# A gated linear-attention layer on eight cores: when rows are prepared, which engine scales outputs, how the decays are loaded

## The edit

- Rows: one preparation in each leaf, with one more in leaf 0 of chunk 0 and in leaf 5 of chunks 5 to 9 (`TWO_AT`). The boundary waits only for the rows that are due by then. The copy of the keys of the next chunk (`keys_by_leaf`), its key products and, in chunk 1, its first gram products have places of their own.
- Outputs: in chunks 13 and 14 GpSimd multiplies the outputs of the chunk before by their decays, at leaf 3, where VectorE did so at leaf 5; the factor 1/SCALE moves into the constant matrix of the norm.
- Decays: SyncE issues four transfers of a quarter each, once the first write `u` of the chunk is formed, instead of one transfer once the state of the chunk before has been scaled. In chunks with outputs the third part of the state is scaled at leaf 7 and not at leaf 6.
- `gc` and `gx` move to another place in SBUF, and ScalarE's wait in chunk 0 for the stores of the projections moves from leaf 4 to leaf 7.

```diff
-    sb("unused2", [P, pair_at[-1] * (P - Y)])
+    gc, gx = sb("gc", [P, 2, GROUPS * CHUNK]), sb("gx", [P, HG, 2 * CHUNK])
+    sb("unused2", [P, pair_at[-1] * (P - Y) - 2 * GROUPS * CHUNK - 2 * HG * CHUNK])
     cols = sb("cols", [P, 2, 3, P])
...
     kt = [sb(f"kt{i}", [P, LEAVES, P]) for i in two]
     wd = [sb(f"wd{i}", [P, LEAVES, P]) for i in two]
 
     pd, bs = sb("pd", [P, GROUPS, CHUNK, HG]), sb("bs", [P, GROUPS, P])
-    gc, gx = sb("gc", [P, 2, GROUPS * CHUNK]), sb("gx", [P, HG, 2 * CHUNK])
+    sb("unused4", [P, 2 * GROUPS * CHUNK + 2 * HG * CHUNK])
...
-    LATE, CARRIED = 5, 5
+    LATE, CARRIED = 5, 3
     STATE_AT = ({1: 0, 3: 2}, {1: 1, 3: 3})
     BASE = (B6, CT, PK[1], GB)
     HALVES = (range(0, 2), range(2, 4))
...
-    AHEAD, FIRST = LEAVES - 1, 1
+    FIRST = 1
+    TWO_AT = (0,) + tuple(LEAVES * c + 5 for c in range(5, 10))
+
+    def prepared_by(m):
+
+        return min(FIRST + m + sum(i < m for i in TWO_AT), STEPS)
 
     def prepared_in(m):
 
-        lo, hi = (min(FIRST + 2 * i, AHEAD + i) for i in (m, m + 1))
-        return range(lo, min(hi, STEPS))
+        return range(prepared_by(m), prepared_by(m + 1))
 
 
     SUMS, TERNARY, GATE = 1, 3, 4
 
         if c == 0:
             return {0: (0, range(1, LEAVES // 2)), 1: (0, HIGH), 4: (1, LOW)}.get(l)
+        if c == 1:
+            return (2, LOW) if l == 4 else None
         if has_out(c + 1):
...
             return {0: (0, range(1, LEAVES // 2), range(1, LEAVES // 2)), 1: (0, HIGH, HIGH), 4: (1, LOW, range(0, 2)), 5: (1, LOW, range(2, 4))}.get(l)
         if l == 0:
             return None if has_out(c) else (c, HIGH, HIGH)
+        if c == 1:
+            return (2, LOW, range(2 * l - 8, 2 * l - 6)) if l in (4, 5) else None
         if has_out(c + 1):
...
-            if 4 * (c - 1) + 4 > 0:
+            if c >= 1:
                 sp.wait_ge(sig["sa"], 4 * (c - 1) + 4)
-            if c >= 1:
-                sp.dma_start(decay[:, :, :].rearrange("p h i -> p (h i)"),
-                                    scratch["ac"][c:c + 1, :].broadcast_to([P, H * P])).then_inc(sig["decay_in"], 16)
+                sp.wait_ge(sig["u"], LEAVES * c + 1)
+                for q in range(GROUPS):
+                    hs = slice(HG * q, HG * q + HG)
+                    sp.dma_start(decay[:, hs, :].rearrange("p h i -> p (h i)"),
+                                 scratch["ac"][c:c + 1, HG * P * q:HG * P * q + HG * P].broadcast_to([P, HG * P])).then_inc(sig["decay_in"], 16)
             if c + 1 == READ:
...
                 pe.wait_ge(sig["sa"], 4 * c + 2)
-                pe.wait_ge(sig["ct_ev"], 8 * c + AHEAD + 8)
+                pe.wait_ge(sig["ct_ev"], prepared_by(8 * c + 8))
...
-            if c == 0 and l == 4:
-                chunk_products(n, range(HG))
-            if not last and c > 0 and l in (1, 3):
+            if c < 2 and l in (3, 4):
+                pe.wait_ge(sig["kk"], n)
+                chunk_products(n, range(2 * l - 6, 2 * l - 4))
+            if not last and c >= 2 and l in (1, 3):
...
-            if s == 0 and n >= 1:
-                if n >= 2:
-                    act.wait_ge(sig["gb_mm"], LEAVES * (n - 1))
-                    act.wait_ge(sig["gx_mm"], n - 1)
-                copy(kk[n % 2][:, :, :, :].rearrange("p g (l t) h -> p (g l) (t h)", t=LEAF),
-                     ke[n % 2][:, :, :, 0:LEAF, :].rearrange("p g l t h -> p (g l) (t h)")).then_inc(sig["kk"], 1)
+
+        def keys_by_leaf(n):
+
+            act.wait_ge(sig["chunk_in"][n % 2], landed(n))
+            if n >= 2:
+                act.wait_ge(sig["gb_mm"], LEAVES * (n - 1))
+                act.wait_ge(sig["gx_mm"], n - 1)
+            copy(kk[n % 2][:, :, :, :].rearrange("p g (l t) h -> p (g l) (t h)", t=LEAF),
+                 ke[n % 2][:, :, :, 0:LEAF, :].rearrange("p g l t h -> p (g l) (t h)")).then_inc(sig["kk"], 1)
...
                     prepared(ahead)
                     by_rows(ahead + 1)
+                if not last and l == (2 if c < 2 else 0):
+                    keys_by_leaf(c + 1)
...
-                    if c == 0:
-                        stored(act)
...
+                    if c == 0:
+                        stored(act)
                     writes(c, 1, 0, 4, DP[1])
...
-                ins = nc.vector.scalar_tensor_tensor(
-                    out=oa[:, o, HG * q:HG * q + HG, t].rearrange("p h t -> p t h"), in0=pq[o % 2][:, q, t], scalar=1.0 / SCALE,
-                    in1=cio[:, q, LEAVES * o + lo:LEAVES * o + hi].rearrange("p l t h -> p (l t) h"), op0=ALU.mult, op1=ALU.mult)
+                ins = mul(oa[:, o, HG * q:HG * q + HG, t].rearrange("p h t -> p t h"), pq[o % 2][:, q, t],
+                          cio[:, q, LEAVES * o + lo:LEAVES * o + hi].rearrange("p l t h -> p (l t) h"))
...
-                if has_out(c - 1) and l == (2 if c + 1 == CHUNKS else CARRIED):
+                if has_out(c - 1) and c + 1 == CHUNKS and l == 2:
...
+        def carried_out(c):
+
+            o = c - FIRST_OUT
+            pool.wait_ge(sig["psum"], o + 1)
+            for q in range(GROUPS):
+                ins = mul(oa[:, o, HG * q:HG * q + HG, :].rearrange("p h t -> p t h"), pq[o % 2][:, q],
+                          cio[:, q, LEAVES * o:LEAVES * o + LEAVES].rearrange("p l t h -> p (l t) h"))
+            ins.then_inc(sig["out"], 1)
...
+                if has_out(c - 1) and not last and l == CARRIED:
+                    carried_out(c - 1)
...
-                        which = {4: (0,), 5: (1,), 6: (2,), 7: (3,)}.get(l, ())
+                        which = {4: (0,), 5: (1,), 7: (2, 3)}.get(l, ())
                     else:
                         which = {2: (0,), 3: (1,), 7: (2, 3)}.get(l, ())
                     for part in which:
-                        pool.wait_ge(sig["decay_in"], 16 * c)
+                        pool.wait_ge(sig["decay_in"], 64 * c)
...
-    norm = np.concatenate([np.eye(P) - 1.0 / P, np.ones((P, P)), np.full((P, 1), LN_EPS)], axis=1).astype(np.float32)
+    norm = np.concatenate([(np.eye(P) - 1.0 / P) / SCALE, np.ones((P, P)), np.full((P, 1), LN_EPS)], axis=1).astype(np.float32)
```

## The computation

```python
def step(St, inp):                       # 16 heads, S = 512 tokens in order, batch 2
    kt, qt, vt, at, bt = inp
    Sk = jnp.einsum('bhij,bhj->bhi', St, kt)
    err = Sk - vt
    Sn = at[..., None] * St - (bt[..., None] * err)[..., None] * kt[:, :, None, :]
    ot = jnp.einsum('bhij,bhj->bhi', Sn, qt)
    return (Sn, ot)
S0 = jnp.zeros((Bb, H, DV, DQK), x.dtype)      # H = 16, DV = DQK = 128
_, outs = jax.lax.scan(step, S0, (tfirst(k), tfirst(q), tfirst(v), tfirst(a), beta.transpose(1, 0, 2)))
...
mu = out.mean(-1, keepdims=True)
var = out.var(-1, keepdims=True)
o = (out - mu) * jax.lax.rsqrt(var + 1e-05) * ln_g + ln_b
g = jax.nn.sigmoid(x @ Wg.T).reshape(Bb, Ss, H, DV)
return (o * g).reshape(Bb, Ss, H * DV) @ Wo.T
...
x = _layernorm(x + _L0_attn_ref(x, ...), axis=-1)
x = _layernorm(x + _L0_ffn_ref(x, ...), axis=-1)   # 1024 hidden units, ternary weights, top 102 kept per token
```

## The kernel as it stood

| what | before |
|---|---|
| median of 3 runs | 645.32 us (644.37 to 647.9) |
| the profiled execution's own time | 643.96 us |
| its span on the slowest core (8 cores: 632.4 to 642.2) | 642.2 us |
| TensorE busy | 590.8 us (92%) |
| VectorE busy | 439.8 us (68%) |
| GpSimd busy | 388.6 us (61%) |
| ScalarE busy | 294.8 us (46%) |
| chain that ended last: TensorE / VectorE | 77% / 13% |
| loads of decays (1 MB written each), median to landing | 14, 5.4 us |

### Profiler output for the unedited kernel

How to read it: one execution, slowest core, us unless ns; L and a number is a source line. 1 busy time by engine, 2 the same in 40 slices (tenths; PEclk the granted TensorE clock), 3 DMA queues, 4 the chain that set the end, 5 groups by cost and what they waited for, 6 DMA issues and landing times.

```text
span 642.2 us, 23654 instructions; the slowest of 8 cores (632.4 to 642.2 us)
## 1 busy us (share of the span) xinstructions
PE 590.8 (92%) x9607; PEld 396.8 (62%) x9607; DVE 439.8 (68%) x1157; ACT 294.8 (46%) x925; POOL 388.6 (61%) x477
## 2 busy tenths in 40 slices
PE   9979898877999999999999999999999999899885
PEld 6444444655676676776767766666676676566453
DVE  3698999952647566566575766766777788754696
ACT  3876876864575444535444444443343333221200
POOL 8183947665275587767877879677394949540000
PEclk9999999999999999999999999999999999997999
DMA  7449786886246643546346434333223220560000
GB/s 222 137 135 308 195 287 210 249 265 187 98 142 176 215 134 106 198 140 189 135 122 209 134 103 162 128 111 102 87 102 109 81 94 3 160 221 2 0 1 9
DMA packets 52144, 90.99 MB, mean 142 GB/s; under 512 B 4146, under 2 KB 33843, under 8 KB 49732
## 3 DMA queue, kind: packets, MB, share of 16 engines
q1 hardware_dynamic: 52036, 89.47, 44.3%
HBM read 64.29 MB, written 24.84 MB: 139 GB/s over the span
## 4 chain that ended last, share of the span: by engine, by line
PE 77%; DVE 13%; issue 4%; ACT 3%; POOL 2%; DMA 1%; SPq 0%; DVEq 0%; ACTq 0%; POOLq 0%
PE ps L943 25%; PE ps L236 9%; PE ps L996 5%; PE ps L917 5%; PE ps L1195 4%; PE ps L938 4%; DVE p_y L323 3%; PE ps L956 3%; PE ps L977 3%; PE ps L1032 2%; DVE p_zw L2000 2%; PE ps L961 2%; DVE p_top L1994 2%; DMA p_vr<-scratch_vr 1%; PE ps L1004 1%
## 5 line engine op out<-in xcount | busy, mean ns | idle before, releaser
L1574 POOL TENSOR_TENSOR p_wd<-p_wd,p_rows 128x128 f32<-128x128 f32 (+2 forms) x95 | 107.1, 1127 | 64.9 <-DVE p_wd L1372 64.9
L943 PE MATMUL ps<-p_wd,p_gp 32*32 32x128 f32 x2688 | 108.7, 271 | 2.2 <-issue 2.2
L1231 ACT ACTIVATE p_rows<-ps 128x128 f32<-128x128 f32 (+1 forms) x128 | 37.7, 295 | 146.5 <-PE ps L917 146.0
L236 PE MATMUL ps<-p_xT,p_w 128*128 128x512 f32 (+1 forms) x256 | 94.2, 522 | 2.5 <-DVE p_y L323 2.5
L323 DVE SCALAR_TENSOR_TENSOR p_y<-ps,p_cw,p_y 128x511 f32<-128x511 f32 (+2 forms) x144 | 79.5, 604 | 21.1 <-ACT p_y L266 20.8
L1376 DVE SCALAR_TENSOR_TENSOR p_first<-ps,keep_sc,p_rows 128x128 f32<-128x128 f32 x128 | 44.4, 347 | 61.6 <-PE ps L943 52.8
L943 PEld LDWEIGHTS ps<-p_wd,p_gp 32*32 32x32 f32 x2688 | 70.0, 104 | 17.1 <-issue 13.8
L236 PEld LDWEIGHTS ps<-p_xT,p_w 128*128 128x128 f32 x256 | 45.9, 192 | 51.8 <-issue 45.2
L1376 DVE SCALAR_TENSOR_TENSOR p_u<-ps,keep_sc,p_ru 128x128 f32<-128x128 f32 x128 | 44.5, 348 | 45.0 <-PE ps L943 43.6
L1574 POOL TENSOR_TENSOR p_state<-p_state,p_decay 128x512 f32<-128x512 f32 x56 | 71.0, 1276 | 0.0
L1574 POOL TENSOR_TENSOR p_ru<-p_rows 128x128 f32<-128x128 f32 x127 | 62.6, 497 | 1.3 <-ACT p_kt L1231 1.3
(11 more groups left out here) (206 smaller groups left out, 1172.6 us busy)
## 6 DMA issues: line engine op xcount, KB each, us to landing
p_decay<-scratch_ac SPq DMA_DIRECT2D x14, 1024.0 KB, 5.4
p_ia<-scratch_ia SPq DMA_DIRECT2D x14, 512.0 KB, 4.3
p_ke<-scratch_ke SPq DMA_DIRECT2D x14, 512.0 KB, 5.0
p_w<-wpack SPq DMA_DIRECT2D x13, 512.0 KB, 11.6
p_rows<-scratch_al SPq DMA_DIRECT2D x104, 64.0 KB
scratch_ia<-p_ia SPq DMA_DIRECT2D x2, 2048.0 KB, 10.4
scratch_ke<-p_ke SPq DMA_DIRECT2D x2, 2048.0 KB, 12.1
scratch_ia<-p_ia SPq DMA_DIRECT2D x2, 1792.0 KB, 7.5
```

The costliest lines, as they stand in the source:

```text
L236: mm = nc.tensor.matmul(ps[:, BANK[u], 0:n], w[hg % 2][:, what, k, hh, :], xT[:, k, lo:S], start=(k == 0), stop=(k == KT - 1))
L943: return nc.tensor.matmul(out, lhsT, rhs, start=False, stop=True, skip_group_check=True)
L1231: copy = lambda o, i: nc.scalar.activation(o, i, ACT.Copy)
L1574: mul = lambda o, a, b: nc.gpsimd.tensor_tensor(o, a, b, ALU.mult)
```

## On the chip

Run time went up by 0.98%.

The changed kernel is slower: 1.0098 times the kernel before, 95% interval [1.0058, 1.0138], about 6.3 us on 645.32. The medians of all executions, 656.07 us against 646.44, hold executions in which a die ran at a lower clock; every ratio here leaves those out. The profiled execution took 653.35 us. The spans of its cores run from 636.5 to 651.6 us, where before they ran from 632.4 to 642.2: in order of speed, the fastest core fell back by 4.1 us and the slowest by 9.4.

A forecast was written before the change was run, and what follows sets the result against it. TensorE was taken to carry the chain of waits, with a row-preparation loop adding waiting in chunk 0. Chunk 0 -6.8, returning preparations +1.3 and decays +0.3 sum to -5.2 us: 640.2 us, between 635.5 and 645.0.

The forecast's parts named there:

- 0.3 us for the decays: Decays loading after a chunk's first write: GpSimd may wait up to 1 us in some chunks, mostly in slack; +0.3 us.
- the strongest way to the other side: Decays 2 us late in eleven chunks, GpSimd's old writes late, TensorE losing 1 us a chunk: 651 us; chance of slower 0.10.
- The gain in chunk 0: Chunk 0 falls from 36.6 to 29 to 30 us with nine row preparations instead of 14, a saving of about 6.8 us.
- The loop of row preparation: Chunk 0: ScalarE copies and TensorE transposes, about 1.8 us a round; leaves the path as later leaves last about 2.9 us.
- 3 us for other gaps: Chunk 0: waiting kept besides the row preparation, 3 us on top of 26, giving 29 to 30 us.
- one group of transposes: Chunks 5 to 9: five row preparations come back where TensorE is full, 5 x 0.25 = +1.3 us.
- The output scaling: Two chunks' outputs scaled on GpSimd: a few operations off VectorE, about 2 us more on GpSimd in each; counted as zero.
- neither engine sets the end there: In the two chunks with outputs scaled on GpSimd, neither VectorE nor GpSimd sets the end, so zero was counted.

## Afterwards

### Why the prediction was wrong

The forecast was 640.2 us, a gain of 5.2 us. Measured was a loss of 1.0% [0.6%, 1.4%], about 6 us, outside the range and in the other direction.

**The main cause is the issue of the four decay transfers behind the first write of a chunk.** GpSimd then waited for the decays for 2.8 to 16.3 us in all, depending on the core, 12.2 us on the slowest, where the kernel before had 0 to 0.9 us. With only the wait for the first write removed from the changed kernel, so that the same four transfers start as soon as the state of the chunk before is scaled, it took 0.9979 [0.9953, 1.0005] of the time before instead of 1.0098 [1.0058, 1.0138]. Chunks 3 to 9 fell from 186.7-198.2 us to 184.8-185.2 us on the eight cores. And the kernel before with nothing but the new loading of the decays took 1.0111 [1.0011, 1.0211].

The step that failed: the prediction counted 0.3 us for the decays, from 5.9 us of room between the first write and the first scaling of the state, 5.4 us to land 1 MB and 1 us for four issues. By these numbers the decays came 0.5 us late already, and the prediction put that into slack. On the slowest core the four took 6.6 us in the median from the first issue to the last landing, and 9.1 us at the worst, where there were about 5.8 us of room, so GpSimd waited in all eleven chunks in which the state is scaled early. In chunk 6 of that core the four issues took 3.38 us and the scaling began 9.2 us after the end of the write. The scaling waits for the last of the four, GpSimd handles its work in order, so the old writes came late too, and TensorE, which was full (24.14 of 25.0 us in a middle chunk before), lost 1.80 us at once; then its granted clock stood at 0.60 and 0.54 for 4 us. There was no slack for the wait. The prediction had named this path as the strongest way to the other side (decays 2 us late in eleven chunks, 651 us) and gave slower a chance of 0.10. The slowest core went that way: its waits, 12.2 us in eleven chunks, were shorter than 2 us each, but the time came out at about 651.6 us, partly by other losses told below. The time is that of the slowest core: a wait that is mild on one core counts by its worst case over eight. The Trainium skill ("DMA: Bandwidth & Descriptors", Rules for kernel authors) says to issue a DMA early and wait on its semaphore late; the kernels with early and with late issue of the four transfers agree, 0.9979 against 1.0098. Why some cores waited for 3 us and others for 16 is open.

**Not all of the slowest core's loss is this wait.** Its chunks 3 to 9 took 198.2 us, 13.4 us more than the median with four early transfers. TensorE's waits for GpSimd's results there sum to 6.4 us, against about 1.2 us with four early transfers. Pauses of TensorE that nothing in the profile released sum to 4.2 us in chunks 3 and 9, the longest 2.90 us, and a stretch of low clock followed both that pause and the one of 1.80 us. With four early transfers such pauses sum to 0.2 us at most on any core, so they may belong to the late issue. But with old rows and old decays one core paused for 2.46 us in chunk 3 too, so the cause of these pauses is open.

**Splitting alone is harmless, but it makes lateness dear.** With one transfer of 1 MB behind the first write the cores waited 0.3 to 5.3 us and the kernel took 1.0021 [0.9982, 1.0060], against 1.0098 with four. The intervals of these two times meet at the edge; the traces show the step more clearly. A quarter lands in a median of 4.5 us on the slowest core, the whole in 5.4 us before, so most of the time for three more issues is delay for whoever waits for the last: the four took 5.8 to 7.1 us from the first issue to the last landing (medians of the cores), the one 4.9 to 5.5 us.

**The gain in chunk 0 was real but sized at 6.8 us; it was 3.2 us** (median of the cores, 35.1 to 31.9), and 2.2 us in the two kernels with the new rows and early decays. The loop of row preparation did leave the path: TensorE's waits for the columns that ScalarE copies fell from 4.6 to 0.6 us, and leaves 2 and 3 from 3.48 and 3.61 us to 1.9 and 2.4-3.5 us. Two terms missed. The prediction took the 36.6 us of the slowest core as the start, 1.5 us above the median. And it kept 3 us for other gaps (26 + 3 us is 29; its saving of 6.8 us belongs to 29.8): on the slowest core TensorE was busy for 25.6 of 31.9 us, so the gaps were 6.3 us. TensorE now stops between two groups or in the middle of one where nothing in the profile released it, here on core 2 of the changed kernel (timeline; one group of 32 matmuls in two parts):

```profile
158.38 0.39 PE L949 MATMUL ps<-p_kk,p_ke 128*32 128x64 f32 x13
...
162.01 0.39 PE L949 MATMUL ps<-p_kk,p_ke 128*32 128x48 f32 x19 [3.25 <-issue]
```

Such pauses sum to 0.3 to 2.8 us a core in the first chunk and its boundary before, and to 3 to 5 us after. Over all of chunk 0 the DMA engines are busy at a share of 0.77 (core 5), and in the 4 us after this pause the granted clock fell as well:

```profile
162.00:164.00 2.00, 1.99 (x33) 1.23 (x34) 1.21 (x6) 0.74 (x4) 0.00 (x0) 0.65 0.00 0
164.00:166.00 2.00, 2.00 (x17) 1.75 (x17) 1.30 (x7) 0.53 (x4) 1.01 (x2) 0.50 0.03 8
```

That the instructions themselves arrive late behind the stores and loads of this stretch would explain it, but no run isolated it. The Trainium skill ("Runtime: NRT & Kernel Launch", Instruction fetch mechanics) says that each engine fetches its instructions by DMA in blocks of 16 KiB; the trace agrees on the size (77 packets with 1.26 MB on its first instruction queue, 16 KB each), and no run here shows that a pause waits for one.

**The rows cost 3.8 us in chunks 3 to 9, not 1.3.** With the decays out of the way (four early transfers) these chunks took 184.8 us against 181.1; with old decays, 185.0 us with the new rows and 181.6 with the old. Chunks 5 to 9 lose 0.5 to 0.7 us each. The prediction had priced one group of transposes, 0.25 us. The trace shows 0.22 us in the leaf with the second preparation, 0.28 us in the next (2.64 to 2.92) and 0.17 us at the boundary (6.45 to 6.62). Chunk 4 has no second preparation and loses 0.94 us in its last leaf and boundary. There ScalarE loads a table and forms the gate in leaf 6, and the row that GpSimd needs in leaf 7 is copied only behind it. Timeline of the end of chunk 4, before (core 0):

```profile
260.87 1.10 POOL L1574 TENSOR_TENSOR p_ru<-p_rows 128x128 f32<-128x128 f32 x2
...
261.93 2.51 POOL L1574 TENSOR_TENSOR p_state<-p_state,p_decay 128x512 f32<-128x512 f32 x2
...
264.49 0.68 PE L956 MATMUL ps<-p_state,p_kk 128*32 128x128 f32 x16
```

and after (core 4):

```profile
262.10 0.28 ACT L1243 ACTIVATE p_kt<-ps 128x128 f32<-128x128 f32 x1
...
262.81 0.46 POOL L1590 TENSOR_TENSOR p_ru<-p_rows 128x128 f32<-128x128 f32 x1 [0.96 <-DVE p_u L1393]
...
263.23 2.50 POOL L1590 TENSOR_TENSOR p_state<-p_state,p_decay 128x512 f32<-128x512 f32 x2
...
265.78 0.68 PE L967 MATMUL ps<-p_state,p_kk 128*32 128x128 f32 x16 [0.94 <-POOL p_state L1590]
```

Before, both rows of `ru` are formed in one go at 260.87, because the rows had long been there; after, the second starts only behind the copy at 262.10, the scaling of the state slips by 1 us against the chunk, and TensorE waits 0.94 us for it. The profile names the write `p_u` as the last releaser, but the code waits there for ScalarE's copy and for a write that was done long before. The copy ends at 262.38, and `ru` starts 0.43 us behind it, where other waiting `ru` start 0.14 us behind theirs. So the late row is the cause by the code, and 0.3 us of the 0.96 us wait stays open. In sum, chunk 0 gives 2 to 3 us and later chunks take at least as much: with the old rows and the old decays the kernel took 0.9964 [0.9942, 0.9987] of the time before, with the new rows and early decays 0.9979 [0.9953, 1.0005].

**The output scaling was counted as zero and was worth 2.2 to 2.7 us.** Chunks 13 and 14 took 31.9 and 31.8 us before (medians of the cores) and 30.5 to 31.0 us in every kernel with the scaling on GpSimd. The leaf in which VectorE did it fell from 5.96 to 4.41 us. No kernel had this part alone; it is read from where the time went. The step that failed is "neither engine sets the end there": four operations took 2.48 us of VectorE in that leaf, just ahead of what TensorE waits for.

### What to carry to other kernels

Here a transfer whose room from issue to use was about its median landing time came late in many chunks, on some cores in all eleven, and with eight cores the worst one is the time. Compare the room with the longest landing of the last piece, and issue at the earliest moment at which the buffer is free. Work that waits in order on an engine passes its wait on to what stands behind it, so price a late load by the chain behind the first user. Removing a small loop from a stretch may uncover another limit: here unexplained pauses of up to 2.8 us a core grew to 3 to 5 us once the loop was gone, so a gap as large as the pauses of the trace before was too small.

### What the runs showed of the hardware

- A pause of TensorE can cost more than its length: after 1.80 us of waiting (0.44 us busy in 2.2 us) the granted clock was 0.60 and 0.54 in the next two stretches of 2 us; after a pause of 3.25 us it was 0.65 and 0.50. With the decays in time the same chunk ran at 1.00. It need not: a pause of 2.30 us at one place of chunk 0 was followed by 0.82 and 0.50 on core 1 of the changed kernel and by 1.00 on core 5.
- A quarter of the decays, 256 KB, took nearly as long to land as the whole 1 MB in one transfer: 4.5 us (3.2 to 7.2, slowest core of the changed kernel) against 5.4 us (4.3 to 9.3, slowest core before). On the two cores with the shortest landings a quarter took 3.6 us.
- The same late transfers cost the cores of one chip very different waits, 2.8 to 16.3 us.
